# Decoder block on one core: group 0 ahead of the second convolution, mask by copies, a separate last group

## What was changed

- The start: the taps of the second half of the convolution come after the first group's maxima, and its exponentials come right after the first half's Silu and the table load. The second half's sigmoid is exp(-ln(1+exp(-x))) with the table already loaded, and a VectorE product gives `u`. What depends on it (x_proj(1), dt_proj, softplus(1)) comes one step later, the store of its rows later in the DMA queue. One half of the split of x (`x_low`) goes from GpSimd to VectorE.
- The mask: from group 9 on, ScalarE copies the mask into PSUM for the next group (`seed`) in place of PE's mask products, and the bottom scores are laid out as a left and a diagonal block, with one maximum over both.
- The end: the loop has 16 steps. The last group's transposes go in three batches into free banks, and its values, projection, norm and gate are made by halves (128 tokens); the expert product of sequence 2 comes ahead of the last gate; the tiles of the scan are spread as 3, 2, 2, 2, 1 over the last places.

```diff
+LAST_TILES = ([22, 23, 24], [25, 26], [27, 28], [29, 30], [31])
-WARM = (2, 2, 2)
+WARM = (4, 2)
-BEHIND = ((LB - 1, "up"), (LB - 1, "down"), (LB - 1, "shared"), (LB - 1, "relu"), (LB - 2, "out"))
+BEHIND = ((LB - 1, "x2T"), (LB - 1, "logits"), (LB - 1, "top"))
-SKIP_AT = 4
+SKIP_AT = (4, 4, 4, 1)
+SEEDED_FROM = 9
...
@@ TensorE @@
-                pe.matmul(s_top, ident_b[:], mask_b[:].unsqueeze(1).broadcast_to((P, QPG, P)),
-                          start=True, stop=False, skip_group_check=True)
+                if i >= SEEDED_FROM:
+                    pe.wait_ge(seeded, 2 * (i - SEEDED_FROM) + 1)
+                else:
+                    pe.matmul(s_top, ident_b[:], mask_b[:].unsqueeze(1).broadcast_to((P, QPG, P)),
+                              start=True, stop=False, skip_group_check=True)
...
+            def scores_low(i):
+                for h in range(QPG):
+                    pe.matmul(s_left[:, h, :], q_sb[:, h * S + P:(h + 1) * S], kv_sb[:, i % 3, 0:P], start=True, stop=True,
+                              skip_group_check=True)
+                pe.wait_ge(seeded, 2 * (i - SEEDED_FROM) + 2)
+                for h in range(QPG):
+                    m = pe.matmul(s_diag[:, h, :], q_sb[:, h * S + P:(h + 1) * S], kv_sb[:, i % 3, P:S], start=False,
+                                  stop=True, skip_group_check=True)
+                m.then_inc(scores_ready, 1)
...
+            pe.wait_ge(w_free, w_unit(i, 2) + 1)
+            last_transposes(0)
+            gate_logits(LB - 1)
+            project(i - 1, 1)
             pe.wait_ge(exp_done, QPG * NG)
+            last_transposes(1)
+            last_transposes(2)
+            last_values(0)
+            up(LB - 1, (0,))
+            last_project(0)
+            pe.wait_ge(o_done, 2 * i)
+            last_values(1)
+            last_values(2)
             up(LB - 1, (1,))
-            idle_products(WARM[0])
+            last_project(1)
             down(LB - 1)
-            pe.wait_ge(gated_ready, B)
...
+            expert_out(LB - 1)
+            pe.wait_ge(proj_added, B)
+            for j in range(2):
+                pe.wait_ge(last_gated, j + 1)
...
-            expert_out(LB - 1)
-            idle_products(WARM[1])
+            idle_products(WARM[0])
...
@@ ScalarE @@
+            def conv_exp():
+                for j in range(DT):
+                    act.wait_ge(conv_done, 3 * (DT + j + 1))
+                    act.activation(sp_e[1][:, j, :], conv[:, j, half(1)], ACT.Exp, scale=-1.0,
+                                   bias=neg_cb[:, j:j + 1]).then_inc(conv_sig, 1)
+            def conv_log():
+                act.wait_ge(conv_sig, 2)
+                act.activation(sp_e[1], sp_e[1], ACT.Ln, bias=1.0).then_inc(conv_sig, 1)
+            def conv_sigmoid():
+                act.wait_ge(conv_sig, 3)
+                act.activation(sp_e[1], sp_e[1], ACT.Exp, scale=-1.0).then_inc(conv_sig, 1)
...
+            def seed(i, o):
+                act.wait_ge(exp_done, QPG * (i + 1))
+                act.activation(o, mask_f[:].unsqueeze(1).broadcast_to((P, QPG, P)), ACT.Copy).then_inc(seeded, 1)
...
-            conv_silu(0)
-            xdbl_copy(0)
-            q_copy(1, 0)
-            conv_silu(1)
-            q_copy(1, 1)
+            conv_silu()
             act.preload_act_table_set("natural_log_exp_and_others")
...
@@ VectorE @@
+            def conv_out():
+                dve.wait_ge(neg_cb_done, 1)
+                dve.wait_ge(conv_sig, 4)
+                for j in range(DT):
+                    dve.scalar_tensor_tensor(out=u[:, j, half(1)], in0=conv[:, j, half(1)], scalar=cb[:, j:j + 1],
+                                             in1=sp_e[1][:, j, :], op0=ALU.add, op1=ALU.mult).then_inc(u_mul, 1)
...
-            for c in range(2):
-                conv_taps(c, 0)
-                conv_taps(c, 1)
+            conv_taps(0, 0)
+            conv_taps(0, 1)
...
                 if s == 0:
-                    for g in LOW_ORDER:
+                    conv_taps(1, 0)
+                    conv_taps(1, 1)
+                    invert_sums(0)
+                    for g in LOW_ORDER[:2]:
                         wq_low(g)
...
```

More of the change, by code:

```diff
@@ L83, in tail_at, with seed_place, parts @@
             if (4 * b + 5 + n, where) == (step, place) and (b, ph) not in BEHIND]
-SKIP_AT = 4
+SEEDED_FROM = 9
+def seed_place(s):
+    if not SEEDED_FROM <= s + 1 < NG:
+        return None
+    return "end" if tail_at(ACT_TAIL, s, "0") else "0"
+def parts(i):
+    return 3 * i if i < SEEDED_FROM else SEEDED_FROM + 2 * i
+SKIP_AT = (4, 4, 4, 1)
 SUMS = TPB + 1
@@ L210, in decoder_kernel, with expert_ps @@
         s_bot = [s_ps[:, 1 + n, :].rearrange("p (h t) -> p h t", h=2) for n in range(2)]
+        s_left, s_diag = (s_ps[:, 1 + n, :].rearrange("p (h t) -> p h t", h=QPG) for n in range(2))
+        s_low = s_ps[:, 1:3, :].rearrange("p n (h t) -> p h n t", h=QPG)
         in_ps = [pt_ps, t_ps, o_ps, proj_ps]
-        last_ps = {"gT": (w_ps, s_ps[:, 1, :]), "x2T": (pt_ps, proj_ps), "up": (s_ps[:, 0, :], s_ps[:, 1, :]),
-                   "logits": o_ps, "down": (t_ps, w_ps), "expert": (s_ps[:, 2, :], pt_ps)}
+        last_pt = [q_sb[:, 0:512], e_sb[:, 0, :, :].rearrange("p h t -> p (h t)")[:, 0:512],
+                   e_sb[:, 0, :, :].rearrange("p h t -> p (h t)")[:, 512:1024]]
+        last_osb = [q_sb[:, 512:1024], e_sb[:, 0, :, :].rearrange("p h t -> p (h t)")[:, 1024:1536]]
+        last_pt_ps, last_o_ps = (w_ps, s_ps[:, 0, :], s_ps[:, 1, :]), (s_ps[:, 2, :], o_ps)
+        last_proj_ps = (pt_ps[:, 0:HID], w_ps[:, 0:HID])
+        last_ps = {"gT": (s_ps[:, 0, :], proj_ps), "x2T": (s_ps[:, 1, :], o_ps), "up": (s_ps[:, 2, :], w_ps),
+                   "logits": s_ps[:, 0, :], "down": (s_ps[:, 1, :], o_ps), "expert": (pt_ps, t_ps)}
+        def expert_ps(b):
+            return last_ps["up"][0] if b == LB - 1 else t_ps
         first_ps = [w_ps, s_ps[:, 2, :], s_ps[:, 1, :]]
@@ L578, in _ @@
             in_proj(1)
-            for s in range(STEPS):
+            for s in range(NG):
                 i, j = s, s - 1
@@ L623, in _, with last_transposes @@
                     pv(j, 3)
-            up(LB - 1, (0,))
-            project(LAST - 1, 1)
+            i, kv = NG - 1, kv_sb[:, (NG - 1) % 3, :]
+            def last_transposes(n):
+                pe.wait_ge(last_scaled, QPG * (2 if n else 1))
+                blocks = [(h, 0) for h in range(QPG)] if n == 0 else [(2 * (n - 1) + h, m) for h in range(2) for m in (1, 2)]
+                for at, (h, m) in enumerate(blocks):
+                    t = pe.transpose(last_pt_ps[n][:, at * P:(at + 1) * P], e_sb[:, i % 2, h, m * P:(m + 1) * P], ident[:])
+                t.then_inc(last_pt_ready, 1)
@@ new lines, in last_values @@
+            def last_values(n):
+                pe.wait_ge(last_pt_out, n + 1)
+                for h in range(QPG) if n == 0 else (2 * n - 2, 2 * n - 1):
+                    o = last_o_ps[1 if n else 0][:, h * P:(h + 1) * P]
+                    if n == 0:
+                        m = pe.matmul(o, kv[:, S:S + D], last_pt[0][:, h * P:(h + 1) * P], start=True, stop=True,
+                                      skip_group_check=True)
+                    else:
+                        at = h % 2 * 2 * P
+                        pe.matmul(o, kv[:, S:S + D], last_pt[n][:, at:at + P], start=True, stop=False, skip_group_check=True)
+                        m = pe.matmul(o, kv[:, S + D:S + 2 * D], last_pt[n][:, at + P:at + 2 * P], start=False, stop=True,
+                                      skip_group_check=True)
+                if n != 1:
+                    m.then_inc(last_pv, 1)
@@ L627, in idle_products, with last_project @@
+            def last_project(a):
+                pe.wait_ge(last_o_done, a + 1)
+                for h in range(QPG):
+                    m = pe.matmul(last_proj_ps[a], last_osb[a][:, h * P:(h + 1) * P], wp_f[:, (NKV - 1) * QPG + h, :],
+                                  start=h == 0, stop=h == QPG - 1)
+                m.then_inc(last_proj, 1)
             def idle_products(n):
                 for _ in range(n):
-                    pe.matmul(last_ps["expert"][0], wqkv_hi[:, 0, 0:P], wqkv_hi[:, 1, 0:512], start=True, stop=True)
@@ L632, in _ @@
+            last_values(1)
+            last_values(2)
             up(LB - 1, (1,))
-            idle_products(WARM[0])
+            last_project(1)
             down(LB - 1)
-            pe.wait_ge(gated_ready, B)
-            pe.wait_ge(w_free, w_unit(NG - 1, 2) + 1)
-            for a in range(2):
-                for j in range(2):
+            expert_out(LB - 1)
+            pe.wait_ge(proj_added, B)
+            for j in range(2):
+                pe.wait_ge(last_gated, j + 1)
+                for a in range(2):
@@ L650, in _ @@
                 m.then_inc(last_full[f"x2T{a}"], 1)
-            idle_products(WARM[2])
+            idle_products(WARM[1])
             for a in range(2):
                 pe.wait_ge(last_x2T[a], 1)
```

(118 more changed lines are left out.)

186 lines of the change are left out of this document (104 added, 82 removed).

## The program it belongs to

```python
x = layernorm(x + attention(x))          # 16 query heads, 4 key/value heads, causal softmax, then a projection
x = layernorm(x + mamba(ctx, z=x))       # below
x = layernorm(x + ffn(x))                # relu(x Wup) Wdown + sum(softmax(top2(x Wg))) * (x We)

# mamba
x = silu(conv1d(ctx @ in_proj.T, conv_w, causal, 4 taps, per channel) + conv_b)
dt_low, B, C = split(x_proj @ x)
dt = softplus(dt_proj @ dt_low + dt_b)
for t in range(L):                        # per sequence
    state = state * exp(dt[t] * A) + dt[t] * x[t] * B[t]
    y[t] = sum(state * C[t]) + D * x[t]
y = y * silu(z)
```

## The kernel as it stood

| what | value |
|---|---|
| median of 3 runs | 307.46 us (305.01 to 307.73) |
| profiled execution, its time | 305.24 us |
| its span in the trace | 303.3 us |
| busy in the span: PE, DVE, ACT, POOL | 280.7 us (93%), 257.9 us (85%), 224.5 us (74%), 152.8 us (50%) |
| busy in 200 to 240 us: PE, DVE, ACT, POOL | 40.00, 30.20, 29.96, 22.51 us |
| busy in 240 to 270 us: PE, DVE, ACT, POOL | 28.24, 29.23, 24.95, 9.69 us |
| granted TensorE clock, 285 to 290 us and 290 to 295 us | 0.81, 0.85 |

### One profiled run, no edit

How to read it: one execution, slowest core, us unless ns; L and a number is a source line. 1 busy time by engine, 2 the same in 40 slices (tenths; PEclk the granted TensorE clock), 3 DMA queues, 4 the chain that set the end, 5 groups by cost and what they waited for, 6 DMA issues and landing times.

```text
span 303.3 us, 5403 instructions
## 1 busy us (share of the span) xinstructions
PE 280.7 (93%) x1864; PEld 239.3 (79%) x1864; DVE 257.9 (85%) x323; ACT 224.5 (74%) x643; POOL 152.8 (50%) x184
## 2 busy tenths in 40 slices
PE   3995899999998998999999999999999999899593
PEld 2653678789896987899888988898988989678373
DVE  0496799969999999995989999987749999998766
ACT  2449989687886799697678887888857897954634
POOL 2481639880926984926174936483624519112100
PEclk9999999999999999999999999999999999999978
DMA  7999300378375718284866566766770647354312
GB/s 233 345 351 275 150 9 2 89 224 198 82 209 96 200 36 207 55 207 80 212 132 171 140 138 145 168 140 134 165 189 0 170 93 192 71 103 78 61 37 69
DMA packets 18954, 42.89 MB, mean 141 GB/s; under 512 B 3304, under 2 KB 9968, under 8 KB 18928
## 3 DMA queue, kind: packets, MB, share of 16 engines
q0 software_dynamic: 5264, 15.73, 28.5%
q1 hardware_dynamic: 13664, 26.82, 27.6%
HBM read 25.64 MB, written 1.18 MB: 88 GB/s over the span
## 4 chain that ended last, share of the span: by engine, by line
PE 50%; DVE 7%; ACT 5%; issue 2%; POOL 0%; POOLq 0%; DVEq 0%; ACTq 0%
PE proj_ps L475 12%; PE o_ps L461 6%; PE s_ps L434 5%; PE pt_ps L449 4%; PE w_ps L357 3%; PE w_ps L358 3%; PE w_ps L359 3%; PE o_ps L462 3%; PE s_ps L424 2%; PE t_ps L551 2%; DVE wqkv_f L1012 2%; PE t_ps L524 1%; PE t_ps L543 1%; ACT e_sb L717 1%; PE t_ps L535 1%
## 5 line engine op out<-in xcount | busy, mean ns | idle before, releaser
L1347 POOL TENSOR_SCALAR e_sb<-e_sb,rsum 128x128 f32<-128x128 f32 x120 | 101.7, 1000 | 18.9 <-DVE rsum L984 18.9
L1012 DVE TENSOR_TENSOR_SCAN wqkv_f<-decay,wqkv_f 128x1024 f32<-128x1024 f32 x32 | 76.0, 2376 | 1.4 <-ACT decay L747 0.2
L1336 POOL DMA_DIRECT2D y_sb<-wqkv_f x27 | 23.2, 859 | 79.5 <-DMA y_sb<-wqkv_f 38.0
L475 PE MATMUL proj_ps<-wp_f,o_sb 128*128 128x256 f32 x256 | 60.8, 380 | 0.4 <-ACT o_sb L732 0.4
L747 ACT ACTIVATE decay<-dt,a_mat 128x255 f32<-128x255 f32 x128 | 54.1, 499 | 0.7 <-DVE dt L1177 0.7
L475 PEld LDWEIGHTS proj_ps<-wp_f,o_sb 128*128 128x128 f32 x256 | 46.2, 190 | 6.7 <-ACT o_sb L732 0.8
L980 DVE TENSOR_REDUCE negmax<-s_ps 128x2 f32<-128x512 f32 (+1 forms) x48 | 31.5, 683 | 15.8 <-PE s_ps L424 15.1
L357 PE MATMUL w_ps<-xT_hi,wqkv_hi 128*128 128x256 f16 x150 | 41.0, 273 | 1.9 <-ACT q_sb L695 1.9
L1004 DVE TENSOR_TENSOR wqkv_f<-du,b_row 128x1024 f32<-128x1024 f32 x32 | 41.0, 1280 | 0.0
L358 PE MATMUL w_ps<-xT_lo,wqkv_hi 128*128 128x256 f16 x150 | 40.9, 273 | 0.0
L359 PE MATMUL w_ps<-xT_hi,wqkv_lo 128*128 128x256 f16 x150 | 40.9, 273 | 0.0
(11 more groups left out here) (194 smaller groups left out, 518.5 us busy)
## 6 DMA issues: line engine op xcount, KB each, us to landing
y_sb<-wqkv_f POOLq DMA_DIRECT2D x27, 512.0 KB, 5.4
b_row<-bc_rows SPq DMA_DIRECT2D x16, 512.0 KB, 4.8
c_row<-bc_rows SPq DMA_DIRECT2D x16, 512.0 KB, 4.4
wp_f<-in_wpT SPq DMA_DIRECT2D x1, 2048.0 KB, 13.1
wqkv_f<-in_wqkvT SPq DMA_DIRECT2D x1, 1536.0 KB, 7.8
resid<-in_x SPq DMA_DIRECT2D x1, 1024.0 KB, 5.3
y_sb<-u POOLq DMA_DIRECT2D x4, 256.0 KB, 3.9
wqkv_f<-in_wqkvT SPq DMA_DIRECT2D x1, 768.0 KB, 7.5
```

Source lines behind the costliest of these rows:

```text
L475: m = pe.matmul(proj_ps[:, a * HID:(a + 1) * HID], o_sb[:, h, a * P:(a + 1) * P], wp_f[:, g * QPG + h, :], start=g == h == a == 0, stop=g ...
L1012: dve.tensor_tensor_scan(h_st[:, t % RING, :], decay[:, t % RING, :], drive[:, t % 2, :], 0.0, ALU.mult, ALU.add).then_inc(scan_done, 1)
L1347: pool.tensor_scalar(e, e, rsum[:, i % 2, 2 * h + n:2 * h + n + 1], 1.0, ALU.mult, ALU.mult).then_inc(e_scaled, 1)
```

## On the chip

New time over old: 1.0095, so slower.

| | before | after |
|---|---|---|
| median | 307.55 us (305.01 to 307.73, 4 runs) | 310.38 us (309.04 to 310.94, 4 runs) |
| profiled execution, its time and span | 305.24 us, 303.3 us | 309.04 us, 307.2 us |
| busy: PE, DVE, ACT, POOL | 280.7, 257.9, 224.5, 152.8 us | 281.1, 257.8, 232.3, 158.5 us |

The ratio after to before is 1.0095, 95% interval 1.0056 to 1.0134: slower by about 1%. The prediction was 298 us.

What follows compares the result with a forecast made beforehand. TensorE was taken to bound the kernel from the start to the last projection. Start 3.5 - 1, mask 3, end 3.5 + 1 sum to 10 us: 307.5 - 10 = 297.5, predicted 298 us, range 292.5 to 304.

Steps and rivals of the forecast that it cites:

- the end: Behind the loop: chain from the last projection's add at 280.46 us to TensorE at 287.50 us shortens, 3.5 us plus 1 us.
- norm and gate by halves and the expert product moved ahead: Behind the loop: 2 us for the expert product moved ahead, 1.5 us for norm and gate work by halves.
- the batches and the tile moved: At the end: the last group's batches and the tile moved off the full VectorE give about 1 us more.
- those 3.26 us: At the end: time the prediction gave to gate transposes and expert product on TensorE at a low clock.
- 3.5 us of TensorE's wait as won: At the start: TensorE's 3.55 us wait before group 1's scores goes with maxima and exponentials moved forward, 3.5 us.
- 1 us as owed: At the start: about 1 us of the gain is given back to the extra exp, ln and exp.
- The mask: In 7 groups: mask products leave TensorE, 0.44 us a group, 3 us in all; ScalarE's copies, 8.3 us, fit its slack.
- The way named to the other side: Seeds and sigmoid delay ScalarE's copies, VectorE delays the scan: near 311 us; slower by over 1% had chance 0.04.

## Review

### Why the prediction was wrong

**The main cause.** The forecast was 298 us, faster by 3%; measured were 310.38 us against 307.55 us. The step that failed most was the end. It took the chain behind the loop to begin with the add of the last projection, as in the kernel before, and credited the new end with 3.5 us for norm and gate by halves and the expert product moved ahead, and 1 us more for the batches and the tile moved. It did not ask when the accumulating DMAs of the last sequence land, whose sum VectorE folds ahead of the gate. In the kernel before they were there about 0.5 us ahead of that fold, so an end shortened by more than that has to wait for them. In both kernels this serial chain begins with the DMA that folds sequence 2, which GpSimd issues right behind 7 us of row scaling; the change left that order as it was. The changed kernel came to it 3.4 us later (issued at 242.01 against 238.59 us), and the last DMA landed at 285.25 us. VectorE waits 5.12 us for it, TensorE then stands nearly idle from 286 to 290 us, and its granted clock is 0.50 to 0.52 (1.2 GHz) from 290 to 296 us. With only the folding DMA moved ahead of that row scaling the kernel took 304.16 us, ratio to the kernel before 0.9939 (0.9905 to 0.9972) in place of 1.0095 (1.0056 to 1.0134): 4.8 us. From group 15's scores to the end it took 44.01 us, against 48.51 us before and 49.36 us as changed. So the new end brings the forecast 4.5 us by the trace, once its data are there; as changed it cost 0.85 us. How that splits among the forecast's terms was not measured. Part of it is the clock: the expert product took 3.26 us at the low clock before and 1.73 us at full clock with the fold early. The forecast took those 3.26 us for gate transposes and expert product together; the row is the expert product alone, and the transposes stand ahead of it.

The late DMAs explain the missing gain at the end, not the whole outcome. In the traces the changed kernel is 3.9 us longer than the kernel before: 1.1 us up to group 0 (input DMAs), 2.8 us from there to group 4, 0.6 us to group 9, 1.5 us less to group 15, and 0.85 us at the end. That the 3.4 us by which the fold came late go back to this lag is read from the traces; no run changed the one without the other. Even with the fold early the kernel was 0.6% faster and not 3%, since the start and the mask did not bring what was forecast either.

That accumulating DMAs must not overlap is stated on the Trainium skill's page "DMA: Bandwidth & Descriptors", in "Rules for kernel authors": one that adds into bytes that another accumulate is writing loses data, so one waits for the other's semaphore. The kernels keep to this: where nothing else stands between, an issue comes some 0.5 us behind the landing ahead of it (landed at 274.61 us and issued at 275.09 us in the changed kernel). No run here tried overlapping ones.

**VectorE's order at the end, a second part.** The change has VectorE do the fold ahead of the add and moments of the last 128 tokens, whose projection was finished by then. So a norm of about 3 us (287.34 to 290.21 us) followed the late fold. With that norm ahead of the fold the kernel took 307.11 us, ratio 1.0047 (1.0011 to 1.0083), about 1.5 us less than the 1.0095 by the ratios, though the intervals overlap a little. This order matters because the DMAs are late: with the folding DMA early and VectorE's order unchanged, TensorE was busy up to the gate.

**The start.** The forecast took 3.5 us of TensorE's wait as won and 1 us as owed. The wait did shrink from 3.55 to 0.69 us, and group 1 came 2.85 us sooner after group 0. Then 5.69 us were lost between the scores of groups 1 and 4. Part of that is the clock in the one profile of the kernel before: the old start took 47.97 us from group 1 to 4 there, at full clock, and 49.75 and 49.45 us in two kernels with the same start where the clock fell to half, so the new start's 53.66 us are 3.9 to 5.7 us more. The term that was missed is where the moved work lands. Timeline of the changed kernel in step 1 and 2, first VectorE, then ScalarE and TensorE:

```profile
42.15 1.91 DVE L1300 TENSOR_TENSOR xT_lo<-xT_f,xT_hi 128x768 f16<-128x768 f32 x2
43.98 1.75 DVE L1107 SCALAR_TENSOR_TENSOR wqkv_lo<-wqkv_f,wqkv_hi 128x1536 f16<-128x1536 f32 x1
...
50.73 0.68 DVE L1128 TENSOR_REDUCE negmax<-s_ps 128x4 f32<-128x512 f32 x1
```

```profile
51.44 0.37 ACT L822 ACTIVATE e_sb<-s_ps,negmax 128x128 f32<-128x128 f32 x1 [2.09 <-DVE negmax L1128]
...
52.83 0.50 ACT L844 ACTIVATE pt_sb<-pt_ps 128x384 f32<-128x384 f32 x1
...
53.47 0.52 PE L498 MATMUL pt_ps<-ident,e_sb 128*128 128x128 f32 x3 [2.43 <-ACT pt_sb L844]
```

Group 2's scores were started at 44.67 us, 2.3 us sooner than before, but their maximum came at 50.73 us, 2.7 us later than before (48.05 us), since the two splits of 1.91 and 1.75 us stand ahead of it with the first scan tile. ScalarE, whose order is fixed, could start the exponentials only then. TensorE waited 2.43 us for the copy behind them, and from 56 to 58 us the granted clock was 0.51. This link is read from the trace; the splits were not moved alone. What the whole start is worth was run twice. With the old start and all else as changed the ratio was 1.0055, against 1.0095; with the folding DMA early in both it was 0.9886 (0.9837 to 0.9935) against 0.9939 (0.9905 to 0.9972). Both differences are 0.4 to 0.5% in favour of the old start and within the intervals. So the start did not win the 2.5 us forecast, and probably cost 1 to 2 us; how much stays open.

**The mask.** The forecast was 3 us, from 0.44 us of TensorE in each of 7 groups. In the loop the kernel with copies was 1.3 us shorter from group 9 to 15 with the fold late and 0.4 us with it early, where executions of the same code in that stretch differ by 0.6 us and more, and in the time they brought nothing: with the mask by TensorE in all groups the ratio was 1.0107, against 1.0095, and with the folding DMA early 0.9930, against 0.9939. The term was mis-sized: 3 us were forecast and at most 1.5 us appear in any trace. The likely reason is that time taken off TensorE's work counts only where TensorE itself paces the group. From 140 us to the end of the kernel with the fold early, TensorE waited 1.7 us for ScalarE's query copies with the mask copies and 0.3 us without them, so part of what the copies spare is handed back as a wait. This is one trace of each.

**The way named to the other side** was that mask copies and sigmoid hold ScalarE up and the later convolution delays the scan, with 311 us. The time came out near that, by luck: the late maximum belongs to it, but the copies as a whole cost nothing measurable, and the main cause, the late chain of DMAs, was not in it.

### What to carry to other kernels

When a tail is shortened, list every input of its first instruction, the landing times of DMAs too, and ask which is next in line: here it was a serial chain of DMAs of about 5 us each, whose start hung on one instruction's place in another engine's fixed order, 43 us ahead of the fold that waited. An order that was harmless before can bind once the rest is shorter: there it had 0.5 us to spare. In such a chain it pays to try the links ahead of the compute in the same engine's order, as the 4.8 us here show. And work moved out of a start goes ahead of something in a later step; look at which engine's in-order wait it then lengthens, before its own duration is counted as the cost.

### What was not expected of the hardware

The same wait of TensorE, 3.5 us near 27 to 30 us, was followed by full clock in the profile of the kernel before (1.00 from 32 to 36 us) and by half clock in two kernels with the same start (0.50 and 0.51 in that stretch: the changed kernel with the old start, with the folding DMA late and early). The wait was 3.55 us in the first and 3.54 us in the other two. Group 1's top scores took 1.05 us in the first and 1.91 and 1.92 us in the others. So an idle time of this length may or may not cost the clock from one execution to the next. The kernel before agrees: of 25 executions on one chip, 7 had a mean granted clock of 0.989 or more and a median of 305.24 us, and 18 had 0.986 or less and a median of 307.08 us; where in those 18 the clock fell was not traced.

GpSimd's scaling of one group's rows, eight instructions of the same shapes each time, took 3.25 us in one place (kernel before, 30.45 us on) and 12.07 us in another (changed kernel, 41.19 us on). Timeline of GpSimd, first the kernel before, then the changed one:

```profile
30.45 3.25 POOL L1347 TENSOR_SCALAR e_sb<-e_sb,rsum 128x128 f32<-128x128 f32 x8 [2.68 <-DVE rsum L984]
```

```profile
41.19 12.07 POOL L1539 TENSOR_SCALAR e_sb<-e_sb,rsum 128x128 f32<-128x128 f32 x8 [5.82 <-DVE rsum L1132]
```

In the first stretch VectorE mostly reduced scores out of PSUM; in the second it ran products and splits of two tiles in SBUF. The Trainium skill's page "SBUF — State Buffer", in "Who interferes with whom", has a VectorE instruction with two SBUF inputs contend with a GpSimd one that reads SBUF; the two durations agree with that. It would also explain the 7 us of scaling ahead of the folding DMA, beside which VectorE ran two such products and a scan; no run took the two apart.
